# Smaller groups of zero products, spread over the first real steps of a transformer block on eight cores

### What does this kernel compute?

```python
xn = layernorm(x)                          # x: 32 x 256 x 128
q, k, v = xn @ wq.T, xn @ wk.T, xn @ wv.T  # 16 heads of 8; rotary on q and k
attn = softmax(q @ k.T / sqrt(8)) @ v @ wo.T
gates = top2(softmax(xn @ Wg.T))           # 16 experts, two picked, renormalised
y = sum over picked e: gate_e * (silu(xn @ We_gate[e].T) * (xn @ We_up[e].T)) @ We_down[e].T
y += sigmoid(xn @ Wsg.T) * ((silu(xn @ Ws_gate.T) * (xn @ Ws_up.T)) @ Ws_down.T)
out = x + attn + y
```

### What was edited?

A `warm` group becomes 2 products of 256 columns instead of 8. There were four groups, all ahead of `xnT.0`: 32 products. Now there are 22, that is 44 products: 13 groups ahead of `xnT.0` and 9 between the steps that follow it, the last before `rope.2.1`. The six lists of steps are set anew. `rope.0.1` stands ahead of `up.0` now, and the last two steps of TensorE trade places. No other code is changed.

```diff
-WARM_PRODUCTS, WARM_COLS = 8, 256
+WARM_PRODUCTS, WARM_COLS = 2, 256
...
 PE_ORDER = """
-warm.0 warm.1 warm.2 warm.3 xnT.0 vg.0 rope.0.0 up.0 up.1 rope.0.1 gates_b.0.3 up.2 xnT.1 gates_b.0.0 vg.1 up.3
-rope.1.0 rope.1.1 gates_b.0.1 gates_b.0.4 up.4 up.5 xnT.2 gates_b.0.2 vg.2 up.6 up.7 rope.2.0 rope.2.1 up.8 up.9
...
-down.30 main.3.14 down.31 main.3.15 up.38 down.32 outT.2 pv.3.1 up.39 out.3 wo.2 down.33 down.34 outT.3 down.35
-down.36 down.37 down.38 wo.3 down.39
+warm.0 warm.1 warm.2 warm.3 warm.4 warm.5 warm.6 warm.7 warm.8 warm.9 warm.12 warm.10 warm.13 xnT.0 warm.11
+warm.14 vg.0 rope.0.0 warm.15 rope.0.1 up.0 warm.16 warm.17 up.1 gates_b.0.3 warm.18 xnT.1 up.2 up.3 gates_b.0.0
+vg.1 rope.1.0 rope.1.1 gates_b.0.1 gates_b.0.4 up.4 gates_b.0.2 xnT.2 up.5 warm.19 up.6 vg.2 up.7 warm.20
+rope.2.0 warm.21 up.8 rope.2.1 up.9 scan.0.0 scan.0.1 up.10 scan.0.2 down.0 scan.0.3 down.1 down.2 scan.0.4
...
+down.33 pv.3.1 outT.2 down.34 out.3 down.35 down.36 wo.2 outT.3 down.37 down.38 down.39 wo.3
 """
 
 ACT_ORDER = """
-pad.0.1 moment.0 pad.0.0 xn.0 xnT.0 vg.0 round.0 gap_tanh.0 moment.1 tanh.0 round.1 xn.1 round.2 gates_b.0.3
...
+pad.0.0 moment.0 pad.0.1 xn.0 xnT.0 vg.0 round.0 gap_tanh.0 moment.1 tanh.0 round.1 xn.1 tanh.1 gates_b.0.3
...
 DVE_ORDER = """
-norm.0.0 norm.0.1 gating.0.0 gating.0.1 split.0 gating.0.2 gating.0.3 norm.1.0 norm.1.1 gating.0.4 rope.0.0
...
+norm.0.0 norm.0.1 gating.0.0 gating.0.1 gating.0.2 split.0 gating.0.3 gating.0.4 norm.1.0 norm.1.1 gating.0.5
...
```

More of the change, by code:

```diff
@@ L105 @@
 PE_ORDER = """
-warm.0 warm.1 warm.2 warm.3 xnT.0 vg.0 rope.0.0 up.0 up.1 rope.0.1 gates_b.0.3 up.2 xnT.1 gates_b.0.0 vg.1 up.3
-rope.1.0 rope.1.1 gates_b.0.1 gates_b.0.4 up.4 up.5 xnT.2 gates_b.0.2 vg.2 up.6 up.7 rope.2.0 rope.2.1 up.8 up.9
-down.0 scan.0.0 scan.0.1 up.10 scan.0.2 up.11 scan.0.3 scan.0.4 down.1 down.2 scan.0.5 scan.0.6 down.3 scan.0.7
-down.4 scan.0.8 up.12 max.0.0 xnT.3 up.13 scan.0.9 down.5 scan.0.10 up.14 scan.0.11 down.6 scan.0.12 main.0.0
-main.0.1 scan.0.13 down.7 scan.0.14 main.0.2 main.0.3 scan.0.15 down.8 scan.1.0 main.0.4 main.0.5 down.9
@@ L111 @@
[L111 to L120, removed]
@@ L121 @@
-main.2.13 scan.3.12 down.24 down.25 main.2.14 scan.3.13 scan.3.14 main.2.15 up.32 main.3.0 main.3.1 scan.3.15
-pv.2.1 main.3.2 max.3.1 main.3.3 up.33 wo.0 main.3.4 down.26 out.2 main.3.5 main.3.6 up.34 down.27 main.3.7
-outT.1 up.35 pv.3.0 main.3.8 main.3.9 up.36 up.37 main.3.10 down.28 main.3.11 down.29 main.3.12 wo.1 main.3.13
-down.30 main.3.14 down.31 main.3.15 up.38 down.32 outT.2 pv.3.1 up.39 out.3 wo.2 down.33 down.34 outT.3 down.35
-down.36 down.37 down.38 wo.3 down.39
+warm.0 warm.1 warm.2 warm.3 warm.4 warm.5 warm.6 warm.7 warm.8 warm.9 warm.12 warm.10 warm.13 xnT.0 warm.11
@@ new lines @@
+warm.14 vg.0 rope.0.0 warm.15 rope.0.1 up.0 warm.16 warm.17 up.1 gates_b.0.3 warm.18 xnT.1 up.2 up.3 gates_b.0.0
+vg.1 rope.1.0 rope.1.1 gates_b.0.1 gates_b.0.4 up.4 gates_b.0.2 xnT.2 up.5 warm.19 up.6 vg.2 up.7 warm.20
+rope.2.0 warm.21 up.8 rope.2.1 up.9 scan.0.0 scan.0.1 up.10 scan.0.2 down.0 scan.0.3 down.1 down.2 scan.0.4
+down.3 scan.0.5 xnT.3 scan.0.6 up.11 scan.0.7 down.4 up.12 max.0.0 scan.0.8 down.5 scan.0.9 up.13 scan.0.10
+scan.0.11 down.6 scan.0.12 down.7 scan.0.13 main.0.0 main.0.1 down.8 scan.0.14 main.0.2 up.14 scan.0.15 main.0.3
@@ new lines @@
+scan.1.0 up.15 max.0.1 main.0.4 main.0.5 rope.3.0 rope.3.1 down.9 main.0.6 scan.1.1 main.0.7 up.16 scan.1.2
+up.17 scan.1.3 scan.1.4 pv.0.0 vg.3 scan.1.5 scan.1.6 up.18 scan.1.7 main.0.8 main.0.9 scan.1.8 down.10 max.1.0
+down.11 scan.1.9 main.0.10 main.0.11 scan.1.10 up.19 main.0.12 scan.1.11 down.12 scan.1.12 main.0.13 main.0.14
+scan.1.13 down.13 scan.1.14 main.0.15 up.20 scan.1.15 down.14 down.15 scan.2.0 main.1.0 max.1.1 up.21 scan.2.1
+scan.2.2 pv.0.1 scan.2.3 scan.2.4 main.1.1 main.1.2 up.22 scan.2.5 out.0 main.1.3 down.16 main.1.4 scan.2.6
@@ new lines @@
+main.1.5 up.23 down.17 main.1.6 scan.2.7 main.1.7 scan.2.8 up.24 scan.2.9 main.1.8 main.1.9 max.2.0 pv.1.0
+scan.2.10 scan.2.11 up.25 scan.2.12 main.1.10 main.1.11 scan.2.13 up.26 main.1.12 scan.2.14 main.1.13 down.18
+scan.2.15 main.1.14 main.1.15 scan.3.0 down.19 max.2.1 main.2.0 main.2.1 scan.3.1 scan.3.2 up.27 scan.3.3
+main.2.2 main.2.3 scan.3.4 pv.1.1 main.2.4 main.2.5 up.28 scan.3.5 scan.3.6 main.2.6 main.2.7 up.29 outT.0
+scan.3.7 main.2.8 pv.2.0 max.3.0 main.2.9 scan.3.8 up.30 scan.3.9 main.2.10 down.20 main.2.11 out.1 main.2.12
@@ new lines @@
+down.21 main.2.13 down.22 main.2.14 scan.3.10 down.23 down.24 main.2.15 main.3.0 scan.3.11 scan.3.12 up.31
+scan.3.13 main.3.1 main.3.2 pv.2.1 main.3.3 down.25 main.3.4 scan.3.14 main.3.5 scan.3.15 up.32 down.26 max.3.1
+up.33 down.27 down.28 wo.0 up.34 outT.1 up.35 main.3.6 main.3.7 down.29 out.2 up.36 wo.1 main.3.8 main.3.9
+pv.3.0 main.3.10 up.37 main.3.11 main.3.12 down.30 up.38 main.3.13 down.31 main.3.14 down.32 main.3.15 up.39
+down.33 pv.3.1 outT.2 down.34 out.3 down.35 down.36 wo.2 outT.3 down.37 down.38 down.39 wo.3
@@ new lines @@
+parts.0.1 xnT.1 tanh.2 parts.0.3 tanh.3 round.2 moment.2 gates_b.0.0 vg.1 round.4 xn.2 gates_b.0.1 round.3
+gap_tanh.1 gates_b.0.4 tanh.4 gates_b.0.2 parts.1.1 tanh.5 xnT.2 parts.1.3 tanh.6 vg.2 tanh.7 tanh.8 moment.3
+tanh.9 tanh.10 xn.3 xnT.3 tanh.11 max.0.0 send_shift.0.0.0 tanh.12 parts.2.1 tanh.13 gap_tanh.2 main.0.0
+main.0.1 parts.2.3 main.0.2 main.0.3 tanh.14 tanh.15 max.0.1 main.0.4 send_shift.0.1.0 main.0.5 main.0.6 tanh.16
+main.0.7 tanh.17 vg.3 tanh.18 main.0.8 main.0.9 max.1.0 send_shift.1.0.0 heads_t.0.0 main.0.10 main.0.11 tanh.19
@@ new lines @@
+main.0.12 main.0.13 main.0.14 parts.3.1 main.0.15 parts.3.3 tanh.20 max.1.1 main.1.0 tanh.21 heads_t.0.1
+main.1.1 main.1.2 tanh.22 main.1.3 send_shift.1.1.0 main.1.4 main.1.5 main.1.6 tanh.23 main.1.7 main.1.8 tanh.24
+max.2.0 send_shift.2.0.0 main.1.9 tanh.25 gap_tanh.3 main.1.10 main.1.11 main.1.12 main.1.13 main.1.14 main.1.15
+max.2.1 heads_t.1.0 main.2.0 main.2.1 tanh.26 tanh.27 send_shift.2.1.0 main.2.2 main.2.3 heads_t.1.1 main.2.4
+main.2.5 tanh.28 main.2.6 main.2.7 tanh.29 outT.0 main.2.8 max.3.0 send_shift.3.0.0 main.2.9 main.2.10 main.2.11
@@ L144 @@
+main.2.12 main.2.13 main.2.14 tanh.30 main.2.15 heads_t.2.0 main.3.0 main.3.1 tanh.31 main.3.2 main.3.3
+heads_t.2.1 tanh.32 main.3.4 max.3.1 main.3.5 tanh.33 send_shift.3.1.0 tanh.34 outT.1 main.3.6 main.3.7 main.3.8
+tanh.35 main.3.9 tanh.36 main.3.10 main.3.11 tanh.37 heads_t.3.0 main.3.12 main.3.13 main.3.14 tanh.38 main.3.15
+tanh.39 heads_t.3.1 outT.2 outT.3
 """
 DVE_ORDER = """
-norm.0.0 norm.0.1 gating.0.0 gating.0.1 split.0 gating.0.2 gating.0.3 norm.1.0 norm.1.1 gating.0.4 rope.0.0
-gating.0.5 gating.0.6 rope.0.1 hidden_u.0 parts.0.0 norm.2.0 parts.0.2 hidden_u.1 parts.0.4 norm.2.1 gating.1.0
@@ L149 @@
[L149 to L163, removed]
@@ L164 @@
-hidden_u.37 out.3 act.39 hidden_u.38 hidden_u.39 wo.2 wo.3 y.3
+norm.0.0 norm.0.1 gating.0.0 gating.0.1 gating.0.2 split.0 gating.0.3 gating.0.4 norm.1.0 norm.1.1 gating.0.5
+gating.0.6 rope.0.0 rope.0.1 hidden_u.0 parts.0.0 hidden_u.1 parts.0.2 norm.2.0 norm.2.1 parts.0.4 hidden_u.2
+rope.1.0 rope.1.1 gating.1.0 gating.1.1 gating.1.2 gating.1.3 hidden_u.3 norm.3.0 hidden_u.4 gating.1.4
+hidden_u.5 gating.1.5 gating.1.6 hidden_u.6 gating.2.0 hidden_u.7 rope.2.0 norm.3.1 hidden_u.8 rope.2.1 scan.0.0
@@ new lines @@
+scan.0.1 hidden_u.9 scan.0.2 scan.0.3 act.10 scan.0.4 scan.0.5 scan.0.6 hidden_u.10 scan.0.7 act.11 gating.2.1
+hidden_u.11 max.0.0 scan.0.8 scan.0.9 act.12 scan.0.10 scan.0.11 scan.0.12 hidden_u.12 scan.0.13 act.13
+gating.2.2 scan.0.14 hidden_u.13 scan.0.15 scan.1.0 act.14 gating.2.3 max.0.1 act.15 hidden_u.14 rope.3.0
+gating.2.4 hidden_u.15 rope.3.1 gating.2.5 scan.1.1 scan.1.2 y.0 scan.1.3 act.16 gating.2.6 scan.1.4 hidden_u.16
+act.17 scan.1.5 scan.1.6 scan.1.7 scan.1.8 max.1.0 hidden_u.17 gating.3.0 scan.1.9 scan.1.10 act.18 scan.1.11
@@ new lines @@
+scan.1.12 hidden_u.18 act.19 scan.1.13 scan.1.14 hidden_u.19 scan.1.15 scan.2.0 max.1.1 act.20 scan.2.1
+hidden_u.20 scan.2.2 act.21 scan.2.3 scan.2.4 hidden_u.21 scan.2.5 act.22 out.0 scan.2.6 gating.3.1 hidden_u.22
+scan.2.7 scan.2.8 act.23 scan.2.9 hidden_u.23 act.24 max.2.0 hidden_u.24 scan.2.10 scan.2.11 act.25 scan.2.12
+scan.2.13 scan.2.14 hidden_u.25 scan.2.15 scan.3.0 gating.3.2 max.2.1 scan.3.1 scan.3.2 act.26 scan.3.3
+hidden_u.26 act.27 scan.3.4 gating.3.3 gating.3.4 hidden_u.27 scan.3.5 scan.3.6 y.1 act.28 scan.3.7 hidden_u.28
@@ L165 @@
+gating.3.5 gating.3.6 max.3.0 scan.3.8 scan.3.9 act.29 out.1 hidden_u.29 scan.3.10 scan.3.11 act.30 hidden_u.30
+scan.3.12 act.31 scan.3.13 hidden_u.31 scan.3.14 scan.3.15 act.32 hidden_u.32 act.33 hidden_u.33 max.3.1 act.34
+hidden_u.34 wo.0 act.35 hidden_u.35 act.36 y.2 hidden_u.36 out.2 act.37 hidden_u.37 wo.1 act.38 act.39
+hidden_u.38 hidden_u.39 out.3 wo.2 y.3 wo.3
 """
 POOL_ORDER = """
-pad.1.0 rstd.0 xnT_low.0 rstd.1 split.1 split.2 xnT_low.1 pad.1.1 rstd.2 split.3 split.4 parts.1.0 xnT_low.2
@@ L169 @@
```

(11 more changed lines are left out.)

### What does the profiler show before the change?

How to read it: one execution, slowest core, us unless ns; L and a number is a source line. 1 busy time by engine, 2 the same in 40 slices (tenths; PEclk the granted TensorE clock), 3 DMA queues, 4 the chain that set the end, 5 groups by cost and what they waited for, 6 DMA issues and landing times.

```text
span 125.1 us, 3251 instructions; the slowest of 8 cores (123.5 to 125.1 us)
## 1 busy us (share of the span) xinstructions
PE 118.2 (95%) x1136; PEld 99.9 (80%) x1136; DVE 94.7 (76%) x259; ACT 79.2 (63%) x198; POOL 56.3 (45%) x73
## 2 busy tenths in 40 slices
PE   6956999999999999999999999999999999999990
PEld 4746879899879896889599779869599698797890
DVE  6248679689999999999989889997987736243252
ACT  7963699893258953478485647868476677587210
POOL 6220839999998910926940000008930000943140
PEclk9997799999999999999999999999999999999999
DMA  4899604086281198083023810970000098001011
GB/s 69 156 254 321 233 0 127 10 210 167 71 179 16 47 256 201 9 186 76 0 74 85 199 37 0 236 149 0 3 7 7 12 242 174 0 0 45 5 42 42
DMA packets 7676, 12.34 MB, mean 99 GB/s; under 512 B 1644, under 2 KB 5868, under 8 KB 6892
## 3 DMA queue, kind: packets, MB, share of 16 engines
q1 hardware_dynamic: 7404, 12.10, 39.0%
q10 hardware_dynamic: 256, 0.03, 0.2%
HBM read 9.91 MB, written 2.15 MB: 96 GB/s over the span
## 4 chain that ended last, share of the span: by engine, by line
PE 82%; DVE 8%; ACT 7%; issue 1%; DVEq 0%
PE gu_bank L433 22%; PE y_bank L585 12%; PE pv_bank L529 12%; PE a_bank L494 12%; PE v_bank L504 11%; PE v_bank L433 3%; ACT rows L646 3%; DVE neg_max L854 3%; PE a_bank L483 3%; PE a_bank L471 2%; PE v_bank L558 1%; PE v_bank L541 1%; DVE hidden L879 1%; DVE rope_s L840 1%; ACT L597 1%; PE a_bank L450 1%
## 5 line engine op out<-in xcount | busy, mean ns | idle before, releaser
L956 POOL TENSOR_TENSOR hidden<-hidden,gates_b 128x256 f32<-128x256 f32 x40 | 28.1, 731 | 43.1 <-DMA gates_b<-gates_dram 35.7
L697 ACT ACTIVATE probs<-a_bank 128x512 f32<-128x512 f32 x64 | 36.4, 595 | 13.7 <-PE a_bank L494 12.5
L854 DVE TENSOR_REDUCE neg_max<-v_bank 128x2 f32<-128x512 f32 x64 | 42.2, 685 | 3.0 <-PE v_bank L504 2.8
L433 PE MATMUL gu_bank<-xnT_high,weights_high 128*128 128x256 f32 x80 | 25.8, 323 | 1.2 <-DVE weights_low L406 1.0
L585 PE MATMUL y_bank<-const,hidden 128*128 128x128 f32 x160 | 23.3, 274 | 0.0
L433 PE MATMUL gu_bank<-xnT_low,weights_high 128*128 128x256 f32 x80 | 23.1, 289 | 0.0
L433 PE MATMUL gu_bank<-xnT_high,weights_low 128*128 128x256 f32 x80 | 23.0, 288 | 0.0
L504 PE MATMUL v_bank<-rows 123*128 123x256 bf16 x128 | 22.8, 274 | 0.1
L494 PE MATMUL a_bank<-rows 125*128 125x256 bf16 x128 | 22.2, 273 | 0.0
L585 PEld LDWEIGHTS y_bank<-const,hidden 128*128 128x128 f32 x160 | 20.5, 191 | 0.4
L433 PEld LDWEIGHTS gu_bank<-xnT_high,weights_high 128*128 128x128 f32 x80 | 15.6, 195 | 2.4 <-issue 2.1
(11 more groups left out here) (85 smaller groups left out, 157.0 us busy)
## 6 DMA issues: line engine op xcount, KB each, us to landing
gates_b<-gates_dram SPq DMA_DIRECT2D x6, 576.0 KB, 7.7
const<-consts SPq DMA_DIRECT2D x6, 256.0 KB, 7.9
parts_dram<-parts SPq DMA_DIRECT2D x4, 384.0 KB, 3.6
rows<-parts_dram SPq DMA_DIRECT2D x8, 192.0 KB
rows<-parts_dram SPq DMA_DIRECT2D x4, 256.0 KB
const<-consts SPq DMA_DIRECT2D x1, 704.0 KB, 8.5
rows<-parts_dram SPq DMA_DIRECT2D x4, 128.0 KB
out<-xin SPq DMA_DIRECT2D x4, 128.0 KB, 1.7
```

The lines of the kernel that those rows point to most:

```text
L433: last = mm(dst, w[i], x_parts[j], start=(n == 0), stop=(n == len(PASSES) - 1))
L697: act_fn(probs[:, n % PB, :, :], src[:, :].rearrange("p (t s) -> p t s", t=T), ACT.Exp, scale=SCALE).then_inc(a_free, 1)
L854: v.tensor_reduce(neg_max[:, half, at, :], src[:, :].rearrange("p (t k) -> p t k", t=T), AX_X, ALU.max, negate=True).then_inc(v_free, 1)
L956: g.tensor_tensor(at, at, gates_b[b % DEPTH][:, min(ch, PAIRS), :], ALU.mult).then_inc(hidden_done, 1)
```

### How fast was the old version?

| what | value |
|---|---|
| median of three runs | 126.88 us |
| the profiled execution | 126.69 us |
| its span on the slowest core, core 2 | 125.1 us |
| spans of the eight cores | 123.5 to 125.1 us |
| TensorE matmul busy, core 2 | 118.2 us (95%) |
| VectorE / ScalarE / GpSimd busy | 94.7 / 79.2 / 56.3 us |
| core 2, 9 to 12 us: granted clock | 0.80 |
| core 2, 12 to 15 us: granted clock | 0.63 |
| core 2, 15 us to the end: granted clock | 1.00 |

### Did it help?

Change in run time: +1.1%.

The kernel with the change took 128.46 us, the median of four runs (128.26 to 128.65), against 126.95 us for the kernel before beside it. The ratio is 1.0114, with a 95% interval of 1.009 to 1.0139: slower by 1.1%. The forecast was 126.4 us. Every median in this document leaves out executions that took over 1.5% longer than the fastest of the same kernel, as two at 143.09 and 144.1 us did, in which all four cores of one die showed a clock near 0.83.

What follows compares the result with a forecast made beforehand. TensorE was taken to set the end. With the clock held, the slowest core would take 124.2 + 0.4 = 124.6 us, 0.5 under 125.1, giving 126.4 us, range 125.6 to 127.5.

Steps and rivals of the forecast that it cites:

- TensorE bounds the kernel near the change: TensorE sets the end: busy 118.2 of 125.1 us, most of its idle time before 15 us, where the change acts.
- nothing for the new orders of the other engines: All engines' lists: amount of work unchanged, TensorE hardly idle from 18 to 115 us; counted zero, uncertainty a few tenths.
- The price of the zeros: TensorE from the first transpose on: nine groups of two, 18 products at 0.12 us each, cost 2.1 us.
- net loss on an undisturbed core: Zeros cost 2.1 us, two early TensorE waits give back about 1.5: 0.4 to 0.6 us more.
- That the clock would hold: Filled early TensorE waits keep every core at full clock; slowest core then 124.2 + 0.4 = 124.6 us instead of 125.1.
- The case for slower in the prediction: Longer wait ahead of the transpose, clock still falls on some core, zeros add 0.5: 127.4 us; chance of slower 0.32.

Runs made afterwards that it cites:

- the first experiments: Old orders with the new zeros, 127.83 us, and new orders with the old zeros, 128.68 us, each measured against the kernel before.

### Why was the prediction wrong?

**That TensorE bounds the kernel near the change, so that only its own list counts, is the step that failed.** The prediction counted nothing for the new orders of the other engines, with a few tenths of uncertainty, because TensorE hardly idles from 18 to 115 us and the amount of work is the same. With the change's orders and the old zeros the kernel took 128.68 us, as slow as the whole change at 128.46. The new orders are enough for the whole loss, in two places: VectorE's small operations are held up before the first scan, and ScalarE sends row maxima late.

**The main cause in the new orders is that before the first scan VectorE's small gating operations stand beside GpSimd's long ones.** Before the change the first scan's place in TensorE's list was reached at 28.80 us on core 6, and with it at 30.35. Five operations on 2 to 64 elements a partition took 0.5 to 1.16 us each between 20 and 28 us. Four of them took 0.88, 1.07, 1.16 and 1.16 us (0.15, 0.16, 0.45 and 0.18 before), each ending within 0.06 us of a GpSimd operation; VectorE's busy time rose by 3.8 us for the same 259 instructions. The hidden products that TensorE waits for stand behind them. With the send of the maxima early and the late zeros out, the kernel took 127.42 us; with three GpSimd operations made 16 times narrower as well, 126.50 us, and the first scan moved from 30.1 to 28.9 us on core 0. The Trainium skill's page "SBUF — State Buffer", section "Who interferes with whom", says that the two engines share a port pair, that a VectorE operation with two SBUF inputs contends with a GpSimd operation that reads SBUF, that a copy or scalar operation in a two-port mode contends too, and that the one that comes second is blocked until the first is done. By that rule the trace agrees: the sum into `gates` has two SBUF inputs and took 1.16 us beside GpSimd and 0.19 without it, while the hidden product, which has one of its two inputs in PSUM, stayed at 0.38 to 0.42 us in all of them.

**The second cause is a late send.** ScalarE's send of one half's row maxima stood seven steps further down its list than the step that makes them, and went out 5.7 us after it, and TensorE waited 0.4 to 1.2 us near 72 us. With the send alone moved up the kernel took 127.42 us, 1.04 us less than the change.

**The price of the zeros was right for their slots and wrong as a sum.** The forecast was 2.1 us for nine groups; 0.24 us a group is 2.2. As a net loss on an undisturbed core it said 0.4 to 0.6 us. With the old orders and the new zeros the kernel took 127.83 us, against 125.80 for those runs of the kernel before in which no core's clock fell: 2.0 us. The zeros cost core 6 only 0.4 us of span. On cores 0, 1 and 4 they pushed another VectorE operation, the sum of the rotary products, from ahead of a GpSimd operation to behind it; it took 1.50 us there and 0.69 on core 6, and the first scan came a microsecond later than on the other cores. That is the main cause once more, read from one trace and not tested by a run. So the two parts of the change don't add up: either alone makes most of the loss. With the new orders six of the nine groups were free: with the early send in both, the kernel took 127.42 us with them and 127.42 without. TensorE's list with zeros and VectorE's list reach the first scan at the same time, 30.2 us, so in the change itself either one would delay it nearly as much alone. A narrow GpSimd split with the zeros kept was not run. As an estimate it would gain some 0.4 us: after the change TensorE began its last two zeros at 27.59 us on core 6 and the next step at 28.12, where the pass behind such a group elsewhere follows after 0.15.

**That the clock would hold was right, and its size nearly.** The forecast was that filling the waits keeps every core at full clock. It counted 0.9 us for that, the slowest core's 125.1 us less the next one's 124.2; 1.1 us was measured. Of 38 runs of the kernel before beside the experiments, nine had no core with a mean clock below 0.99 and took 125.58 to 126.30 us; 29 had one or more below and took 126.54 to 127.61 us. No run of the change, nor of the old orders with the new zeros, had a core below 0.996. With the new orders and the old zeros three runs stayed at 0.996 or more too, where the second rotary product stands in the longest wait. Two more, of 131.09 and 131.84 us, had a core at 0.983 and 0.987; in the first, which has a trace, the clock was full at the start and fell to 0.50 behind a wait of 1.89 us for the late maxima. So either part seems enough for the start, and the late send can cost the clock as well. This gain is in the 128.46 us, and hides part of the loss.

**The sum.** 126.95 before, less 1.1 for the clock (medians 126.92 with a lower clock and 125.80 without, of the runs beside the first experiments), plus 1.5 up to the first scan, plus 1.0 for the send, is 128.4; 128.46 was measured. The terms are those of core 6 and of the runs named, and that they fit so closely is in part luck. The experiments don't give all of it back: with the early send, no late zeros and the narrow GpSimd operations the kernel still took 126.50 us, 0.6 more than the 125.91 of all nine runs of the kernel before whose clock held, and this rest stays open. The case for slower in the prediction, zeros added to a core whose clock still falls, gave 127.4 us and was not what happened. The wait ahead of the first transpose did grow, to as much as 1.6 us, but no clock fell.

### What carries over to other kernels?

When a change rewrites every engine's order, a busy TensorE is no proof that the other lists have slack. Follow the chain for each engine that feeds it, and ask which operations of VectorE will now start just behind a long one of GpSimd. A shift of 0.3 us is enough to swap the two. An operation whose duration is five times its usual one, and that ends where a neighbour's ends, is a wait in the guise of work, and it shows as busy time, not as idle time. Judge filler on TensorE by taking it out: where the product behind it waits for another engine anyway, it costs nothing. And keep a small send right behind the step that makes its data.

### What did the runs show of the hardware?

- Small VectorE operations between SBUF tensors took 0.14, 0.17 and 0.19 us, and 0.87, 1.17 and 1.16 us when a GpSimd operation of 512 elements a partition was under way. That includes a copy of 4 elements and a scalar operation on 2 elements (1.07 us). Operations of VectorE that read PSUM kept their 0.4 and 0.69 us.
- Which of the two began first decided who was long: a VectorE sum of 512 elements took 1.50 us begun 0.14 us behind a GpSimd operation that took 1.09, and 0.69 us begun 0.17 us ahead of one that then took 1.46.
- Two bf16 zero products of 256 columns in a row of float32r passes cost 0.24 us, of which the pass behind them takes part: 0.20 or 0.21 us to the next start instead of 0.12.
- A 4 KB load of row maxima that was issued 1.4 us behind the start of the row loads on the other queue held TensorE 1.19 us; issued 5.5 us earlier, in another run, it held nothing.
- A wait of TensorE of 1.89 us near 72 us was followed by a granted clock of 0.50 to 0.51, the lower level of 1.2 GHz, from 74 to 77 us.
